# Replicated H1 and H2 through DMA, multiplied in SBUF by VectorE and GpSimd

## The edit

H1 and H2 are stored to the scratch in HBM with H3, and all three come back replicated into SBUF, H1 and H2 in `h1rep` and `h2rep`. TensorE's spreading, the split into `head` and `rest`, ScalarE's copies and the bias matmuls are gone; VectorE takes H out of PSUM and adds the bias. VectorE and GpSimd multiply SBUF by SBUF. The two layers use the same tiling of 12 tiles of 128 rows, and what is left of both is one tile of 56 rows (unit L), so that a pair has 25 tiles in seven units. GpSimd multiplies three of the four tiles of side 1, and all four in the last unit (`OWN1`). H and the loads run two pairs ahead. The core of the diff:

```diff
+U, V, J, I = 13, 9, 3, 4
+SPARE = 11
+MAIN = U * V
+LAST_H, LAST_K = SPARE * J, V * I
+
+LEFT_H = F - LAST_H
+LEFT_K = (F - LAST_K, F + 1 - LAST_K)
+LEFT_AT = (0, 32)
+LEFT_ROWS = LEFT_AT[1] + LEFT_H * LEFT_K[1]
+
+
+UNITS = (("A", 0), ("A", 1), ("L", None), ("A", 2), ("B", 0), ("B", 1), ("B", 2))
+
+OWN1 = (1, 1, 0, 1, 1, 1, 0)
...
+            def load_x(rep, rows_, m, signal):
+
+                flat = rep[:, m % 2].rearrange("p i n -> p (i n)")
+                by_v = rows_.rearrange("(v i) n -> v (i n)", i=I)
+                sp.dma_start(flat[0:MAIN, :], by_v[0:V, :].unsqueeze(0).to_broadcast([U, V, I * 2 * N])).then_inc(signal, 16)
+                sp.dma_start(flat[MAIN:128, :], by_v[V:V + 1, :].to_broadcast([SPARE, I * 2 * N])).then_inc(signal, 16)
+
+            def load_h(rep, rows_, m, signal):
+
+                flat = rep[:, m % 2].rearrange("p j n -> p (j n)")
+                by_u = rows_.rearrange("(u j) n -> u (j n)", j=J)
+                sp.dma_start(flat[0:MAIN, :], by_u.unsqueeze(1).to_broadcast([U, V, J * 2 * N])).then_inc(signal, 16)
+                sp.dma_start(flat[MAIN:128, :], by_u[0:SPARE, :]).then_inc(signal, 16)
+
+            def load_a_x(m):
+                load_x(x0rep, x0p[m], m, a_in[m % 2])
+
+            def load_a_h(m):
+                load_h(h1rep, h_dram[m % 2, 0, 0:F, :], m, a_in[m % 2])
+
+            def load_b(m):
+                load_h(h2rep, h_dram[m % 2, 1, 0:F, :], m, b_in[m % 2])
+                load_x(h3rep, h_dram[m % 2, 2, :, :], m, b_in[m % 2])
+
+            def load_left(m):
+                for layer, k in enumerate(LEFT_K):
+                    here = slice(LEFT_AT[layer], LEFT_AT[layer] + LEFT_H * k)
+                    by_h = h_dram[m % 2, layer, LAST_H:F, :]
+                    by_k = (h_dram[m % 2, 2] if layer else x0p[m])[LAST_K:LAST_K + k, :]
+                    sp.dma_start(left_h[here, m % 2, :], by_h.unsqueeze(1).to_broadcast([LEFT_H, k, 2 * N])).then_inc(left_in[m % 2], 16)
+                    sp.dma_start(left_x[here, m % 2, :], by_k.unsqueeze(0).to_broadcast([LEFT_H, k, 2 * N])).then_inc(left_in[m % 2], 16)
...
+            for n in range(PAIRS - 2):
+                m = n + 2
+
+                if m % BATCH == BATCH - 1 and m // BATCH + 2 < PAIRS // BATCH:
+                    sp.wait_ge(h_made, (m + 1) * 2)
+                    load_x0t(m // BATCH + 2)
+
+                after_unit(n * NU + END_A)
+                load_a_x(m)
+                sp.wait_ge(h_stored[m % 2], (m // 2 + 1) * 32)
+                load_a_h(m)
+                load_left(m)
+                after_unit(n * NU + NU - 1)
+                load_b(m)
...
                 if 2 * m + r:
-                    pe.wait_ge(h_rest, 2 * m + r)
-                for par in range(2):
-                    half = slice(par * D, (par + 1) * D)
-                    nc.tensor.matmul(hbanks[0:ROWS, par, 0:2 * COLS_H], ones[half, :], bias_rows[half, :, :].rearrange("p b c -> p (b c)"),
-                                     start=True, stop=False)
+                    pe.wait_ge(h_taken, 2 * m + r)
                 for b in range(2):
                     for par in range(2):
                         half = slice(par * D, (par + 1) * D)
-                        last = nc.tensor.matmul(hbanks[0:ROWS, par, b * COLS_H:(b + 1) * COLS_H],
-                                                x0t_sb[half, m // BATCH % 2, m % BATCH, 2 * r + b, :], gw_sb[half, :],
-                                                start=False, stop=(b == 1))
+                        last = nc.tensor.matmul(hbanks[0:ROWS, par, b * COLS_PAD:(b + 1) * COLS_PAD],
+                                                x0t_sb[half, m // BATCH % 2, m % BATCH, 2 * r + b, :], gw_sb[half, :], start=True, stop=True)
                 last.then_inc(h_made, 1)
...
-            def spread_h(u):
-                n, layer = u // NU, 0 if unit(u)[0] == "A" else 1
-                if u % NU == 0:
-                    pe.wait_ge(h_rest, 2 * (n + 1))
-                for part, source in enumerate((head, rest)):
-                    for side in range(2):
-                        if part == 0 and u >= AHEAD:
-                            before = u - AHEAD
-                            if side == 0:
-                                pe.wait_ge(side0_done, before + 1)
-                            else:
-                                pe.wait_ge(hpool_copied, before + 1)
-                                pe.wait_ge(side1_done, MAINS[before])
-                        rows_ = slice(side * SIDE1, side * SIDE1 + F)
-                        last = nc.tensor.matmul(bank(u, side).rearrange("p (b e) -> p b e", e=D), sel[rows_, pattern_of(u), :],
-                                                source[rows_, n % 2, :, layer, :], start=(part == 0), stop=(part == 1))
-                        if part == 1:
-                            last.then_inc(spread, 1)
...
+                if layer == "L":
+                    if n == 0:
+                        pe.wait_ge(c2_loaded, 96)
                     else:
                         pe.wait_ge(z_taken, n)
-                pe.wait_ge(side0_done, u + 1)
-                if j is not None:
-                    pe.wait_ge(side1_done, MAINS[u])
-                for i in range(tiles):
-                    if i == (0 if j is None else 1):
-                        pe.wait_ge(pool_done, u + 1)
-                    rows_ = K if layer == "B" and j is not None and i else k
-                    weights = (c1 if layer == "A" else c2)[0:rows_, tile_index(layer, j, i), :]
+                    for which, to in enumerate("AB"):
+                        here = slice(LEFT_AT[which], LEFT_AT[which] + LEFT_H * LEFT_K[which])
+                        for side in range(2):
+                            last = nc.tensor.matmul(acc[to][side * O:(side + 1) * O, :], c_left[here, :], buf[here, side, 0, :],
+                                                    start=(to == "B"), stop=False)
+                    last.then_inc(contracted, 1)
+                    return
+                own = OWN1[k]
+                for i in range(I):
+                    if i == 0 and own:
+                        pe.wait_ge(side1_done, SIDE1_COUNT[u])
+                    if i == own:
+                        pe.wait_ge(pool_done, POOL_COUNT[u])
+                    weights = (c1 if layer == "A" else c2)[:, i, j, :]
                     for side in range(2):
-                        last = nc.tensor.matmul(acc[side * O:(side + 1) * O, :], weights, prod[0:rows_, u % PRODS, side, i, :],
-                                                start=(first and i == 0), stop=(final and i == tiles - 1))
+                        last = nc.tensor.matmul(acc[layer][side * O:(side + 1) * O, :], weights, buf[:, side, i, :],
+                                                start=(k == 0 and i == 0), stop=(j == J - 1 and i == I - 1))
...
-            def copy_for_pool(u):
-                act.wait_ge(spread, 2 * (u + 1))
-                if u >= HPOOLS:
-                    act.wait_ge(pool_done, u - HPOOLS + 1)
-                nc.scalar.copy(hpool[:, u % HPOOLS, :], bank(u, 1)).then_inc(hpool_copied, 1)
...
-            def rests(m, r):
-                dve.wait_ge(h_head, 2 * m + r + 1)
-                src = hbanks[0:ROWS, :, 0:2 * COLS_H].rearrange("p k (b c) -> p k b c", c=COLS_H)[:, :, :, 0:2 * D]
-                cut = [t[0:ROWS, m % 2].rearrange("p (r b k) l e -> p r b k (l e)", r=2, b=2)[:, r].rearrange("p b k c -> p k b c") for t in (head, rest)]
-                nc.vector.tensor_tensor(out=cut[1], in0=src, in1=cut[0].bitcast(F32), op=ALU.subtract).then_inc(h_rest, 1)
+            def take_h(m, r):
+                dve.wait_ge(h_made, 2 * m + r + 1)
+                if r == 0 and m:
+                    dve.wait_ge(h_stored[(m - 1) % 2], ((m - 1) // 2 + 1) * 32)
+                src = hbanks[0:ROWS, :, 0:2 * COLS_PAD].rearrange("p k (b c) -> p k b c", c=COLS_PAD)
+                dst = h_sb.rearrange("p l (r b k) e -> p r l k b e", r=2, b=2)[:, r]
+                for layer in range(3):
+                    cut = slice(layer * D, (layer + 1) * D)
+                    bias = gb_sb[0:ROWS, cut].unsqueeze(1).unsqueeze(1).to_broadcast([ROWS, 2, 2, D])
+                    nc.vector.tensor_tensor(out=dst[:, layer], in0=src[:, :, :, cut], in1=bias, op=ALU.add)
+                dst = hsum[:, m].rearrange("p (r b k) -> p r k b", r=2, b=2)[:, r]
+                bias = gb_sb[0:ROWS, 3 * D:COLS_H].unsqueeze(1).to_broadcast([ROWS, 2, 2])
+                nc.vector.tensor_tensor(out=dst, in0=src[:, :, :, 3 * D], in1=bias, op=ALU.add).then_inc(h_taken, 1)
 
             def multiply(u):
-                layer, j, tiles = unit(u)
-                k = k_rows(u)
-                if x_first_use(u):
-                    wait_x(dve, u)
+                layer, j = kind(u)
+                k = u % NU
+                if first_use(u):
+                    wait_loaded(dve, u)
+                if u == 0:
+
```

(222 more changed lines are left out.)

167 lines of the change are left out of this document (54 added, 113 removed).

## What the kernel has to compute

```python
X0 = feature_emb
X = X0
for gw, gb, cw, cb in layers:
    H = jnp.einsum('bhd,de->bhe', X0, gw) + gb
    Xn = jnp.einsum('bhd,bmd,ohm->bod', H, X, cw) + cb[None, :, None]
    pools.append(Xn.sum(axis=-1))
    X = Xn
rep = jnp.concatenate(pools, axis=-1)
return rep @ fcW.T + fcb
```

## Baseline

| what | value |
|---|---|
| time, median of 3 (range) | 1141.03 us (1139.53 to 1141.85) |
| profiled execution: time, span | 1140.37 us, 1138.3 us |
| granted TensorE clock, mean | 0.978 |
| PE busy | 1058.0 us, 93% |
| DVE busy | 702.6 us, 62% |
| POOL busy | 720.3 us, 63% |
| ACT busy | 249.0 us, 22% |
| DMA | 154.11 MB, mean 135 GB/s |

### One profiled run, no edit

How to read it: one execution, slowest core, us unless ns; L and a number is a source line. 1 busy time by engine, 2 the same in 40 slices (tenths; PEclk the granted TensorE clock), 3 DMA queues, 4 the chain that set the end, 5 groups by cost and what they waited for, 6 DMA issues and landing times.

```text
span 1138.3 us, 13907 instructions
## 1 busy us (share of the span) xinstructions
PE 1058.0 (93%) x5136; PEld 367.1 (32%) x5136; DVE 702.6 (62%) x659; ACT 249.0 (22%) x522; POOL 720.3 (63%) x294
## 2 busy tenths in 40 slices
PE   1799999999999999999999999999999999999998
PEld 0233333333333333333333333333333333333322
DVE  1457656567666566656567666566656566666575
ACT  1122222212222212222212222212222212222211
POOL 2267657757567666657757567666657757567665
PEclk9999999999999999999999999999999999999999
DMA  8654332334432234322343322343423333422210
GB/s 192 169 214 158 158 111 106 132 155 158 163 126 99 117 158 188 158 111 80 130 184 158 158 96 104 147 158 158 158 109 114 130 153 158 157 104 98 115 74 1
DMA packets 22811, 154.11 MB, mean 135 GB/s; under 512 B 3219, under 2 KB 3837, under 8 KB 15090
## 3 DMA queue, kind: packets, MB, share of 16 engines
q1 hardware_dynamic: 19418, 148.12, 34.5%
q10 hardware_dynamic: 3328, 5.12, 1.6%
HBM read 147.71 MB, written 5.51 MB: 135 GB/s over the span
## 4 chain that ended last, share of the span: by engine, by line
PE 80%; DVE 10%; issue 6%; DMA 2%; ACT 1%; SPq 1%; DVEq 0%; ACTq 0%
PE ps L336 59%; PE ps L309 15%; DVE prod L468 8%; PE ps L290 4%; DVE z L476 2%; PE ps L285 2%; DMA rows_sb<-rows_dram 2%; PE ps L347 1%; ACT hsum L389 0%; DVE prod L502 0%; DVE w L504 0%; DVE rest L451 0%; DVE ysum L478 0%; DVEq L463 0%; DVEq L466 0%
## 5 line engine op out<-in xcount | busy, mean ns | idle before, releaser
L336 PE MATMUL ps<-prod,c 117*64 117x512 f32 (+2 forms) x3328 | 803.3, 618 | 0.0
L546 POOL TENSOR_TENSOR prod<-hpool,h3rep 117x1024 f32<-117x1024 f32 (+1 forms) x160 | 342.6, 2150 | 242.1 <-ACT hpool L404 242.0
L546 POOL TENSOR_TENSOR prod<-hpool,x0rep 117x1536 f32<-117x1536 f32 (+1 forms) x128 | 371.9, 2917 | 166.2 <-ACT hpool L404 166.2
L468 DVE TENSOR_TENSOR prod<-ps,h3rep 126x1536 f32<-126x1536 f32 (+2 forms) x288 | 317.4, 1157 | 133.7 <-PE ps L309 133.7
L336 PEld LDWEIGHTS ps<-prod,c 117*64 117x64 f32 (+2 forms) x3328 | 218.7, 140 | 437.4 <-issue 426.4
L468 DVE TENSOR_TENSOR prod<-ps,x0rep 117x512 f32<-117x512 f32 (+1 forms) x224 | 295.9, 1368 | 19.3 <-PE ps L309 19.3
L404 ACT COPY hpool<-ps 128x512 f32<-128x512 f32 x288 | 170.1, 590 | 580.7 <-PE ps L309 580.7
L309 PE MATMUL ps<-head,sel 39*128 39x512 f32 x576 | 161.9, 504 | 45.0 <-DVE prod L468 44.3
L451 DVE TENSOR_TENSOR rest<-ps,head 104x512 fp32r<-104x512 f32 x64 | 44.2, 691 | 242.4 <-ACT hsum L389 242.4
L309 PEld LDWEIGHTS ps<-head,sel 39*128 39x128 f32 x576 | 60.2, 185 | 238.7 <-issue 121.4
L309 PE MATMUL ps<-rest,sel 39*128 39x512 f32 x576 | 124.8, 400 | 0.0
(11 more groups left out here) (36 smaller groups left out, 38.8 us busy)
## 6 DMA issues: line engine op xcount, KB each, us to landing
x0rep<-x0p_dram SPq DMA_DIRECT2D x32, 1872.0 KB
h3rep<-h_scratch SPq DMA_DIRECT2D x32, 1404.0 KB
x0rep<-x0p_dram SPq DMA_DIRECT2D x32, 468.0 KB
h3rep<-h_scratch SPq DMA_DIRECT2D x32, 468.0 KB
x0t_sb<-x0t_dram SPq DMA_DIRECT2D x8, 832.0 KB, 15.0
h_scratch<-h ACTq DMA_DIRECT2D x64, 78.0 KB
prod<-cw_dram SPq DMA_DIRECT2D x2, 624.0 KB, 23.4
sel_raw<-sel_dram SPq DMA_DIRECT2D x1, 576.0 KB, 9.6
```

Source lines behind the costliest of these rows:

```text
L336: last = nc.tensor.matmul(acc[side * O:(side + 1) * O, :], weights, prod[0:rows_, u % PRODS, side, i, :], start=(first and i == 0), stop=( ...
L468: nc.vector.tensor_tensor(out=prod[0:k, u % PRODS, side, 0:own, :], in0=h, in1=x[0:k, 0:own, side * N:(side + 1) * N], op=ALU.mult).then_i ...
L546: nc.gpsimd.tensor_tensor(out=prod[0:rows_, u % PRODS, 1, first:tiles, :], in0=h, in1=x_tiles(u)[0:rows_, first:tiles, N:2 * N], op=ALU.mu ...
```

## Measured

Run time went up by 19.2%.

The changed kernel takes 1360.13 us (median of 4 runs, 1359.01 to 1363.72) against 1141.44 us; the ratio is 1.192, interval 1.189 to 1.195. It is 219 us slower. Ratios leave out runs more than 1.5% above the fastest run of their kernel, which matters once, for the kernel in which GpSimd multiplies nothing.

What follows compares the result with a forecast made beforehand. It took VectorE and GpSimd, taking turns on SBUF operands, as the bound: 18.3 + 21.9 = 40.2 us a pair, 1286 us over 32 pairs, plus 46 us of start and some friction, 1340 us, range 1060 to 1400.

Steps and rivals of the forecast that it cites:

- TensorE stops being the limit: TensorE, spreading and bias matmuls gone: 25 tiles at 0.97 us plus 1.7 us of H, 25.8 us a pair.
- The sum a pair: VectorE's products, 18.3 us, and GpSimd's, 21.9 us, take turns: 40.2 us a pair, 1286 us over 32 pairs.
- The start: Time ahead of the first product: 46 us, added to the pairs' 1286 us with some friction.
- The DMA term: Loads and stores: about 7.3 MB a pair at 377 GB/s, under 20 us, not setting the end.
- The rival of 910 us: Engines do not hinder each other; TensorE's 25.8 us with waiting makes 27 us a pair, about 910 us; 17%.

Runs made afterwards that it cites:

- short loads: Changed kernel, but from pair 2 on each replicated load writes only 9 of 117 main rows, all products kept: 1364.69 us, ratio 1.196.

## Afterwards

### Why the prediction was right

**The main cause.** VectorE's products came to read both operands from SBUF, as GpSimd's do, and the two engines' products then ran one after the other: 39.7 us a pair instead of 33.9. Shown by one edit: with VectorE's factor back in PSUM its four-tile product took 2.29 instead of 3.37 to 4.26 us and GpSimd's three-tile product 3.49 instead of 4.59 us; and with that and short loads the kernel took 854.55 us, while with the short loads alone it took 1364.69 us. Conversely the kernel before, with that operand copied to SBUF by ScalarE, went from 1141 to 1524 us. The Trainium skill, "SBUF — State Buffer", section "Who interferes with whom", states that a VectorE instruction with two SBUF inputs contends with a GpSimd instruction that reads SBUF, and it calls the port pair that they share an exclusive lock. The traces agree: around 500 us VectorE's records end 2.15, 0.55 and 2.14 us behind the end of GpSimd's product, and alone these products take 2.28, 0.68 and 2.28 us.

**TensorE stops being the limit.** Right; its own term was 2.3 us too high. It was forecast at 25.8 us a pair, from the old kernel's 0.97 us a tile; with VectorE's factor in PSUM and short loads, where TensorE is the limit again, a pair took 23.5 us and a tile 0.88 us (674.0 us over 32 times 24); why a tile took less there was not followed. In the changed kernel TensorE's contraction waited 385.8 us for VectorE, where before it had not waited at all.

**The sum a pair.** 18.3 us of VectorE's products and 21.9 us of GpSimd's, one after the other, were 40.2 us; measured 39.7. The step held because the single durations could be read from the kernel before, where the engines did not hinder each other, and because some engine was multiplying nearly all the time: the records of both engines' products cover 38.2 of the 39.7 us. That the sum comes so close is in part luck. Neither engine multiplies for 1.5 us a pair, which the prediction had not counted, and about 2 us of the 40.2 overlap at the handovers. VectorE's other work, 3.9 us a pair, was not in the sum either, and cost nothing, since GpSimd multiplied meanwhile.

**The start: mis-sized.** The prediction took the old 46 us ahead of the first product, and 8 us of friction for the rest. Without 32 times 39.7 us the changed kernel's span has 89 us left, and the old one's, without 32 times 33.9, 54 us. The first product did come early, at 33.8 us, but TensorE then stood 59.9 us for an x0t load issued behind the loads of pairs 0 and 1. Issuing it first took 29 us off (1330.88 us). The wait in the changed kernel:

```profile
PE ps L288 <- DMA x0t_sb<-x0t_dram: 59.9, 1, 59.9
```

The 35 us by which the start was too short, less 16 us for half a us a pair, nearly make up the gap between 1340 and 1360; the one error hid part of the other.

**The DMA term: wrong in size, without effect on the time.** The prediction put about 7.3 MB a pair at 377 GB/s, under 20 us. The traffic was 271.40 MB, 8.5 MB a pair, since the leftover rows, the stores of H and x0t were left out. Worse, the rate: 377 GB/s was worked out from the old kernel's busy share as if all 16 engines could be kept busy. With VectorE's factor in PSUM and full loads, where loads set the pace, the mean was 207 GB/s, and a pair took 38.1 us. The queue had 70.1% of the 16 engines' time, not all of it, and by the prediction's own way of working it out (255.43 MB in 70.1% of 1308.5 us) its rate was 278 GB/s: from 400 to 700 us a packet of 12288 bytes took 723 ns there, 506 ns in the kernel before. That the loads don't set the end was still right, by 1.6 us a pair.

**The rival of 910 us.** It had the engines not hinder each other at all, and TensorE set 27 us a pair. Its condition was brought about by the factor in PSUM, and the kernel took 1306.1 us, not 910, because of the DMA term. Even had the engines run freely, the change would have been slower. The rival's reasoning for TensorE is confirmed only by the run that also cut the loads, at 854.55 us.

**What stays open.** Why the packets of the full loads take longer than the old kernel's, and what more engines would give. Counted every 50 ns from 400 to 700 us in the run with VectorE's factor in PSUM and full loads, exactly 13 packets were under way 65% of the time and more than 13 only 16%; the mean was 12.4, and there were never fewer than 6. The Trainium skill, "DMA: Bandwidth & Descriptors", section "Rules for kernel authors", states that an access whose outermost dimension is under 16 confines a DMA to at most that many engines. The trace agrees: the replicated loads have 13 outermost. So does the run with short loads on SBUF operands, where that dimension is 9, and 11 for the spare rows: 9 or 11 packets were under way 21% of the time, 13 only 3%. So, as an estimate, the full loads kept nearly all of the engines busy that they used, 12.4 of 13; no run gave them 16. The store of H, which has 22% of the chain that ended last in the run with full loads and the factor in PSUM, and the order of loads on one queue behind it, were not tried apart either.

### What to carry to other kernels

Before moving an operand of VectorE from PSUM to SBUF, look whether GpSimd reads SBUF at the same time: if so, add the two engines' times instead of taking the larger. If they can't be kept apart, GpSimd's help may be worth less than nothing; compare the sum with VectorE alone. When one limit is moved away, price the next one from a queue that is really full, and cross both edits in runs: either alone would here have hidden what the other was worth.

### What the runs showed of the hardware

- An instruction's record includes its wait for the other engine's reads: VectorE's 512-element product was recorded at up to 5.0 us with 0.68 us of work, and the engine shows 1260.5 us (93%) busy for 29 tiles a pair, while without GpSimd's products it does 48 tiles a pair in 1006.3 us. Busy time is no proof of work here.
- On VectorE the wait hits only products with two SBUF operands. With the main factor in PSUM and full loads the only one left, the leftover product, took 1.21 to 3.34 us, the others 0.68 and 2.29 us at most:

```profile
L429 DVE TENSOR_TENSOR prod<-ps,x0rep x192: 679/1480/2292, 35.2 to 1285.0; 128x2048 f32<-128x2048 f32 x96, 128x512 f32<-128x512 f32 x96
...
L423 DVE TENSOR_TENSOR prod<-left_h,left_x x32: 1206/1296/3335, 96.1 to 1279.2; 56x1024 f32<-56x1024 f32 x32
```

- VectorE's product takes the same time with two SBUF operands (2.286 us) as with one (2.284 us), if GpSimd is quiet, and in the changed kernel layer A's long products took the same at 63 and at 200 GB/s of DMA (3371 ns both on VectorE, 4592 and 4591 ns on GpSimd).
- TensorE's mean granted clock was 0.978 of 2.4 GHz in the kernel before, where TensorE was 93% busy, 0.877 in the changed one (66% busy, with waits between the units; 335 of the 1359 us at 1.2 GHz), and 0.999 with VectorE's factor in PSUM and short loads (91% busy). What the lower clock cost was not measured apart; TensorE has 11% of the chain that ended last there.
